# Cross attention of a decoder layer: query blocks at every second step, another place for the second probability buffer

**Profile.** One profiled execution on the slowest core, in us unless ns is written; L12 is line 12 of the kernel. 1 busy time (PEld: TensorE's weight loads), 2 busy tenths in 40 slices (PEclk: granted clock), 3 DMA queues, 4 the chain that ended last, 5 costly groups with the idle time before them and its releaser, 6 DMA issues.

```text
span 409.8 us, 5131 instructions; the slowest of 8 cores (407.4 to 409.8 us)
## 1 busy us (share of the span) xinstructions
PE 375.1 (92%) x1810; PEld 275.8 (67%) x1810; DVE 318.6 (78%) x567; ACT 227.2 (55%) x425; POOL 110.4 (27%) x121
## 2 busy tenths in 40 slices
PE   0589899999999998999999999979987899999995
PEld 0457688888888547788888878738874458744542
DVE  4899999992999996995848066977986965888662
ACT  4476999665433406748633286042669972445571
POOL 1001135030122243000040000219768661612221
PEclk9999999999999999999999999989996989999999
DMA  8965209924037311556953999406365342000001
GB/s 171 305 190 168 67 8 254 323 104 102 0 76 243 120 26 56 150 130 207 264 145 110 294 337 276 164 0 201 109 205 179 130 120 87 1 2 0 27 26 51
DMA packets 27784, 55.58 MB, mean 136 GB/s; under 512 B 1264, under 2 KB 1648, under 8 KB 27760
## 3 DMA queue, kind: packets, MB, share of 16 engines
q1 hardware_dynamic: 27760, 55.27, 45.5%
HBM read 54.22 MB, written 1.05 MB: 135 GB/s over the span
## 4 chain that ended last, share of the span: by engine, by line
PE 51%; DVE 25%; ACT 8%; issue 7%; DMA 4%; POOL 3%; SPq 0%; POOLq 0%; DVEq 0%; ACTq 0%
PE ps L1817 6%; PE ps L1945 5%; PE ps L1998 5%; PE ps L1887 5%; PE ps L1641 4%; PE ps L1646 4%; PE ps L1642 4%; DMA raw<-in_w_down 3%; PE ps L1821 3%; PE ps L1862 3%; DVE tm_ab L1203 2%; DVE w_lo L1103 2%; PE ps L2084 2%; PE ps L1987 2%; DVE tm_xi L1224 2%
## 5 line engine op out<-in xcount | busy, mean ns | idle before, releaser
L1103 DVE TENSOR_TENSOR w_lo<-raw,w_hi 128x2048 fp32r<-128x2048 f32 x15 | 34.2, 2283 | 7.7 <-ACT w_hi L742 7.7
L1641 PE MATMUL ps<-tm_x_hi,w_hi 128*128 128x512 f32 x80 | 32.0, 400 | 1.2 <-ACT tm_x_hi L786 1.2
L1642 PE MATMUL ps<-tm_x_hi,w_lo 128*128 128x512 f32 x80 | 31.6, 395 | 0.0
L821 ACT ACTIVATE raw<-raw 128x2048 f32<-128x2048 f32 x12 | 23.0, 1913 | 15.0 <-DMA raw<-in_w_down 15.0
L742 ACT ACTIVATE w_hi<-raw 128x2048 fp32r<-128x2048 f32 x14 | 26.8, 1920 | 7.8 <-PE ps L1887 3.1
L1817 PE MATMUL ps<-cm_x_hi,w_hi 128*128 128x512 f32 x64 | 25.3, 396 | 0.4 <-DVE cm_rl L1340 0.4
L1887 PE MATMUL ps<-w_hi,cm_k_hi 128*128 128x512 f32 x64 | 25.0, 390 | 0.0
L1817 PE MATMUL ps<-cm_x_hi,w_lo 128*128 128x512 f32 x64 | 24.9, 390 | 0.0
L1887 PE MATMUL ps<-w_lo,cm_k_hi 128*128 128x512 f32 x64 | 24.9, 389 | 0.0
L1887 PE MATMUL ps<-w_hi,cm_k_lo 128*128 128x512 f32 x64 | 24.9, 389 | 0.0
L777 ACT ACTIVATE tm_mx<-ps,gain 128x512 f32<-128x512 f32 (+1 forms) x36 | 20.3, 654 | 7.4 <-PE ps L1631 7.3
(11 more groups left out here) (252 smaller groups left out, 1061.2 us busy)
## 6 DMA issues: line engine op xcount, KB each, us to landing
raw<-in_w_gate SPq DMA_DIRECT2D x8, 1024.0 KB, 6.9
raw<-in_w_up SPq DMA_DIRECT2D x8, 1024.0 KB, 6.0
raw<-in_w_down SPq DMA_DIRECT2D x8, 1024.0 KB, 7.4
raw<-in_w_key SPq DMA_DIRECT2D x5, 1024.0 KB, 8.9
raw<-in_w_value SPq DMA_DIRECT2D x5, 1024.0 KB, 7.7
tm_xi<-in_x SPq DMA_DIRECT2D x2, 1024.0 KB, 13.3
raw<-in_w_q SPq DMA_DIRECT2D x2, 1024.0 KB, 7.0
raw<-in_w_o SPq DMA_DIRECT2D x2, 1024.0 KB, 6.8
```

The source lines that it names most:

```text
L821: s.activation(w, w, ACT.Abs, accum_out=sums[:, i // NI, i % NI:i % NI + 1]).then_inc(mag_done, 1)
L1103: v.tensor_tensor(w_lo[n % RING][:, :, :], raw[home[i]][:, :, :], w_hi[n % RING][:, :, :].bitcast(F32), ALU.subtract).then_inc(lo_done, 1)
L1641: mm(out[:, 0:N[c]], w_hi[i][:, k, cols], xh[k], start=k == 0, stop=False)
L1642: mm(out[:, 0:N[c]], w_lo[i][:, k, cols], xh[k], start=False, stop=False)
```

**Timings so far.**

- median of 3 runs: 413.38 us
- the three runs: 412.78, 413.38, 449.75 us
- the profiled execution: 411.6 us, span of its slowest core 409.8 us
- span of the eight cores: 407.4 to 409.8 us
- busy share of the span: PE 92%, DVE 78%, ACT 55%, POOL 27%

**Reference program.**

```python
def _L0_xattn_ref(x, context, Wq, Wk, Wv, Wo, bo):
    q = (x @ Wq).reshape(B, Nq, HEADS, DIM_HEAD).transpose(0, 2, 1, 3)
    ...
    sim = jnp.einsum('bhid,bhjd->bhij', q, k) * SCALE
    attn = jax.nn.softmax(sim, axis=-1)
    out = jnp.einsum('bhij,bhjd->bhid', attn, v)
    out = out.transpose(0, 2, 1, 3).reshape(B, Nq, HEADS * DIM_HEAD)
    return out @ Wo + bo

def _weight_quant(w):
    scale = 1.0 / jnp.clip(jnp.mean(jnp.abs(w)), 1e-05)
    wq = jnp.clip(jnp.round(w * scale), -1.0, 1.0) / scale
```

**Patch.** Query blocks 3 to 7 stand at steps 0, 2, 4, 6 and 8 instead of 0 to 4, on TensorE and in ScalarE's copies. The second probability buffer moves from the place of the high part of x (which the query blocks read) to the end of the buffers, and VectorE's wait for all query blocks before it writes there goes. The FFN panels that were treated from steps 0, 2, 4 and 6 on are treated from steps 1, 3, 5 and 7 on.

```diff
-    prob = [p0, fixed("xa_p1", [P, GH, OWN], F32, xx0)[0]]
+    prob = [p0, fixed("xa_p1", [P, GH, OWN], F32, kv_end)[0]]
...
-                if QUERIES_AHEAD + u < PAIRS:
-                    take_q(QUERIES_AHEAD + u)
+                if u in QUERY_STEPS:
+                    take_q(QUERIES_AHEAD + QUERY_STEPS.index(u))
...
-                if u == TT:
-                    dve.wait_ge(q_done, PAIRS)
                 v.tensor_copy(prob[gq % 2][:, :, tt * P:(tt + 1) * P], pP[u % 2]).then_inc(p_taken, 1)
...
-                if QUERIES_AHEAD + u < PAIRS:
-                    queries(QUERIES_AHEAD + u)
+                if u in QUERY_STEPS:
+                    queries(QUERIES_AHEAD + QUERY_STEPS.index(u))
...
 QUERIES_AHEAD = 3
+QUERY_STEPS = [0, 2, 4, 6, 8]
+assert QUERIES_AHEAD + len(QUERY_STEPS) == PAIRS
 FFQ_EARLY = 2
 FFQ_VECTOR = 5
-FFQ_STEPS = [0, 2, 4, 6, 9, 12]
+FFQ_STEPS = [1, 3, 5, 7, 9, 12]
```

**After the run.** Slower: a run takes 1.1% more time than it did.

The changed kernel took 417.89 us (median of 5 runs; before 413.09 us, 5 runs on the same occasion): 1.0108 of before, 95% interval 1.009 to 1.0126. By the ratio it is slower by about 4.5 us (3.7 to 5.2). Some executions of every kernel have one die at a lower clock; all ratios here leave those out, and for the experiments the ratio is given and not the median. The profiled execution took 417.89 us, with a span of 416.1 us on its slowest core.

The account below looks back on a forecast made before the run. TensorE was taken to bound the kernel from 286.4 to 303.4 us, then ScalarE. ScalarE 1.8 late at unit 9, about 1 given back and about 0.5 of room were summed to +0.5 us: 413.9 us, range 410.5 to 417.

Parts of the forecast that it names:

- The mechanism: In the softmax loop: scores of step u wait for unit u-1, behind ScalarE's copy of step u-2's block, which waits for TensorE.
- the sum: Whole kernel: all gains and losses of the change together, +0.5 us, no change that matters.
- The turn: Scores, query block, copy and exponentials in the loop: 1.09 + 2.75 + 0.5 + 1.37 plus hand-overs, 5.8 us per two units.
- The lower clock: TensorE while queries run: gaps of about 1 us bring half clock, three blocks add 8 us, 422 us; slower by over 2%: 0.06.
- ScalarE is 1.8 late: At unit 9 of the softmax loop: it starts at 313.2 us, where before the five units and the raise put it at 311.4.
- It gives about 1 back: ScalarE from unit 9 to the table load: waits around 318 go with TensorE at full clock, load some 0.8 us later.
- About 0.5 of room: Output projection behind ScalarE's table load: it had about 0.5 us of room for the later load.
- The removed wait is worth nothing: At unit 4: dropping VectorE's wait for all query blocks gains nothing by itself.
- The panels have room for a step: FFN panels in the softmax loop: treating them one step later costs nothing.

**Why the prediction missed.**

The prediction was 413.9 us, in 410.5 to 417.0, no change that matters. Measured: 417.9 us, 1.1% slower. It lies outside the range.

**The cause.** The change closes a loop through two engines. The scores of an even step need a bank that the exponentials of the unit before free; ScalarE, in order, has the copy of the last query block ahead of those exponentials; the copy waits for the block; TensorE runs the block behind its own last scores. A turn, from one set of scores to the next, is the sum of all four, 1.16 + 2.96 + 0.5 + 1.51 + 0.14 = 6.27 us, and five copies stand 26.6 us apart where they stood 14.0 apart before (with fewer units between them). Moving ScalarE's copy behind the next unit's exponentials, and nothing else, took the changed kernel from 1.011 of before to 0.992, and the stage from the first exponential to ScalarE's table load behind the last one from 45.4 to about 38 us. That is the shown cause. The same move in the kernel before gave 1.4 us of this stage, so some 6 of the 7.5 us belong to the loop that the change closed.

**The mechanism** was forecast, with every member of the loop, and so was the direction: ScalarE late at unit 9 (units counted from 0). What failed is the price of a turn, and a term that was left out of the sum.

**The turn, forecast 5.8 us, four of them from 289.4 to 312.7.** This is the step that failed first. The three later turns took 6.2 to 6.3. All four took 26.6 us and not 23.3; with TensorE's first wait filled by discarded matmuls, and the clock full, they took 25.0 on six cores, so the price of the turn was 1.7 us short over four turns. The prediction took members of the loop from the spacing of pieces that follow each other without a break: 2.75 or 2.8 us for a query block (half of two, the second of which overlaps the end of the first) and 1.37 for a unit of exponentials. In a loop the next engine waits for the end of the piece, so its length from start to end counts: 2.96 to 3.01 for the block (its first matmul takes 0.50 us and not 0.39) and 1.51, with 0.14 for the semaphore; the scores took 1.16 and not 1.09. The trace before has these two lengths, on core 5, in the last of the five blocks on its chain and in the first unit (286.89 to 288.39):

```profile
300.44 2.98 PE ps L1945 x12
```

```profile
286.89 0.37 ACT L968 ACTIVATE xa_E<-ps,nm 128x128 f32<-128x128 f32 x1 [1.76 <-DVE nm L1468]
...
288.18 0.21 ACT L968 ACTIVATION_READ_ACCUMULATOR xa_E<-ps,nm 128x1 f32 x1
```

**The lower clock, forecast as a way to 422 us and left out of the sum.** It came, but once: behind the first wait of 2.2 us the granted clock stood at 0.72 and 0.85 of full (an average over stretches of both levels, 2.4 and 1.2 GHz), and the first turn took 7.86 us on the profiled core and 7.8 to 7.9 on all eight. With eight discarded matmuls in that wait the turn was 6.3 and the loop 1.5 to 1.6 us shorter on six cores. It was treated as all or nothing; what came was one set of scores and part of one block at the lower clock. The Trainium skill, "TensorE: Matmul & The Clock Gate", section "Why this matters for your kernels", advises against idle gaps between bursts of matmuls because the clock falls behind them, but only against longer ones than this; here it fell behind a wait of 2.2 us, and the measurement decides.

**"ScalarE is 1.8 late" at unit 9.** It was 5.1, and 5.2 on the profiled core: 29.7 us from the first exponential to those of unit 9, against 24.5. The price of the turns is 1.7 of the difference and the lower clock 1.6.

**"It gives about 1 back".** From unit 9 to the table load took 15.8 us after. Before, it took 16.6 on the profiled core and one other, where 0.8 is given back as forecast, but 15.9 on the other six, where it is 0.1. Those two are the cores on which the lower clock ran for some 6.8 us from about 309 on; three others had 3.4 us of it there, and on three it came later. So the term was read from a core that was not typical.

**"About 0.5 of room" in the output projection.** No row showed it, and none was seen: six of the eight cores lost 5.0 us up to the table load, and 5.0 as well up to the first addition of the projection (56.2 to 56.3 before, 61.2 to 61.4 after). Besides, 0.8 late with 0.5 of room gives 0.3, and the sum says 0.5.

**"The removed wait is worth nothing".** The runs bear this out: new place and missing wait alone leave the stage at 40.4 us, as before, and the kernel at 0.998 (0.993 to 1.0025).

**"The panels have room for a step".** Wrong in both directions. In the old kernel the panels' new steps cost 1.9 us: VectorE's clamp starts just behind GpSimd's conversion, takes 2.90 us and not 1.23, and holds up the maxima. In the changed kernel they save 1%: with the panels at their old steps ScalarE's raise of a panel, 2 us, falls into the loop, TensorE's wait grows to 3.2 us, the lower clock comes again on six of eight cores, and the kernel stands at 1.021 of before, not 1.011.

The sum, measured: +5.1 at unit 9, -0.1 to the table load on six cores and -0.8 on two, nothing behind it. The mean over the cores is 4.8 us on this stage and 4.8 on the span; the kernel lost 4.5 by the ratio (3.7 to 5.2).

**What to carry to other kernels.**

Before thinning out one engine's work, write down the ring of waits that each turn then has, over every in-order engine, and price it with the time of each piece from its start to the end that the next engine waits for, hand-overs included, not with the spacing of back-to-back pieces. A long instruction that stands ahead of the one another engine waits for belongs behind it: here one order on ScalarE was worth 1.9% of the kernel. And read more than one core, where a clock or a wait enters the sum.

**What the runs showed of the hardware.**

- TensorE's clock fell behind the wait of 2.2 us in the first turn on all eight cores, and not behind those of 1.65, 1.30 and 1.21 us in the next turns. With the first wait filled, two of eight cores showed it behind the wait of 1.65 us instead (core 4: 0.91, then 0.67, from 296 to 304). With the panels at their old steps it fell in or behind a wait of 3.2 us on six cores and not on the other two, and in the kernel before in or behind one of 2.5 us on five cores and not on three. A wait that is harmless in one place is not in another, and its length alone does not decide.
- A clamp of 128x2048 on VectorE, 1.23 us alone, took 2.90 us when it started 0.07 us behind GpSimd's conversion of 1.90 us. A few tenths in the order of two engines that exchange nothing decide over 1.7 us, and shifting the panels by one step put two such clamps where ScalarE waits for the maxima behind them.
